# A two-layer graph network on one core: node windows 40 wide in place of 64

## The diff under test

The window is 40 wide in place of 64 in both loops. The number of passes, the widest span divided by the window plus one, was a shift by 6 and is now a multiplication by 52429 and a shift by 21. The PSUM tiles `psA` and `psV` keep their size, and only the leading columns of each are used.

```diff
-LOGW = 6
-W = 1 << LOGW
+W = 40
+OVER_W, BITS = 52429, 21
...
-nc.vector.tensor_scalar(npass[0:1, 0:1], npass[0:1, 0:1], LOGW, None, ALU.logical_shift_right).then_inc(pass_step, 1)
+nc.vector.tensor_scalar(npass[0:1, 0:1], npass[0:1, 0:1], float(OVER_W), None, ALU.mult).then_inc(pass_step, 1)
 dve.wait_ge(pass_step, 3)
+nc.vector.tensor_scalar(npass[0:1, 0:1], npass[0:1, 0:1], BITS, None, ALU.logical_shift_right).then_inc(pass_step, 1)
+dve.wait_ge(pass_step, 4)
 nc.vector.tensor_scalar(npass[0:1, 0:1], npass[0:1, 0:1], 1.0, None, ALU.add).then_inc(pass_step, 1)
-dve.wait_ge(pass_step, 4)
+dve.wait_ge(pass_step, 5)
...
-psA = ps("psA1", [P, BANKS, 2 * NB * W])
-psV = ps("psV1", [P, 2, OCT * 2 * W])
+psA = ps("psA1", [P, BANKS, GE])
+psV = ps("psV1", [P, 2, GE])
...
-ins = nc.tensor.matmul(psV[:, c, :], V[:, n, :], A[:, c, n, :, :].rearrange("p o w -> p (o w)"),
+ins = nc.tensor.matmul(psV[:, c, 0:2 * OCT * W], V[:, n, :], A[:, c, n, :, :].rearrange("p o w -> p (o w)"),
...
-                     psA[:, q % BANKS, :].rearrange("p (u b w) -> p b u w", u=2, b=NB),
+                     psA[:, q % BANKS, 0:2 * NB * W].rearrange("p (u b w) -> p b u w", u=2, b=NB),
```

More of the change, by code:

```diff
@@ L58, in gnn @@
     FAR = 2.0 ** 20
+    assert all(v * OVER_W >> BITS == v // W for v in range(NP)) and NP * OVER_W < 2 ** 31
     assert NT % (2 * CH) == 0 and 7 * MG * GE // 2 <= NP and NGRP % MP == 0 and D == P and ITERS >= 3 and NCH >= 8
@@ L996, in sum_edges @@
                 idxs = sb("idxs1", [P, GPL, GT], i32)
-                psA = ps("psA1", [P, BANKS, 2 * NB * W])
-                psV = ps("psV1", [P, 2, OCT * 2 * W])
+                psA = ps("psA1", [P, BANKS, GE])
+                psV = ps("psV1", [P, 2, GE])
+                assert 2 * NB * W <= GE and OCT * 2 * W <= GE
                 psK = ps("psK1", [P, GE])
```

## The computation

```python
dst = (12500 * uniform(400000) ** 2.0).astype(int32)      # then sorted
h = relu(layernorm(x))
# layer 0
msg = relu(concat([h[src], h[dst], w[:, None]]) @ W1 + b1) @ W2 + b2
agg = segment_max(msg, dst)                               # 0 where a node has no edge
x = x + relu(concat([h, agg]) @ U1 + c1) @ U2 + c2
h = relu(layernorm(x))
# layer 1: 8 relations, each a combination of 4 bases
proj = einsum('ni,rio->nro', h, (w_comp @ weight).reshape(8, 128, 128))
x = x + relu(h @ root + segment_sum(proj[src, type], dst) + bias)
```

## The kernel as it stood

| | |
|---|---|
| timed runs, median of 3 | 8195.1 us (8191.52 to 8199.02) |
| span of the profiled execution | 9683.0 us |
| its first edge loop, first to last gather issued | 87.2 to 4951.2 us |
| its second edge loop, first to last gather issued | 5084.2 to 9616.9 us |
| busy: TensorE / VectorE / ScalarE / GpSimd | 6106.0 / 3925.0 / 911.4 / 6065.9 us |
| mean granted TensorE clock | 0.739 |

### Profiler output for the unedited kernel

The page is one execution under the profiler, slowest core; times in us unless marked ns, Lnnn a source line. Parts: engine busy times, 40 slices in busy tenths (PEclk is TensorE's granted clock), DMA queues, the critical chain, the costliest instruction groups (busy, mean ns, idle before and its releaser), DMA issues. The chain is left out here.

```text
span 9683.0 us, 98708 instructions
## 1 busy us (share of the span) xinstructions
PE 6106.0 (63%) x23786; PEld 4063.2 (42%) x23786; DVE 3925.0 (41%) x6979; ACT 911.4 (9%) x1485; POOL 6065.9 (63%) x6297
## 2 busy tenths in 40 slices
PE   5777777777777777777774455555455555544555
PEld 4444544445444444544453333333333333333333
DVE  4444444444444444444452333333333333333333
ACT  3111111111111111111131000000000000000001
POOL 4666666666666666666646666666666666666664
PEclk7777777777777778777886666666667666766677
DMA  5222222222332233323231111111111111111112
GB/s 153 80 80 81 79 81 80 80 81 79 81 80 80 79 81 81 81 79 81 79 98 43 47 46 46 47 46 47 47 45 47 46 46 47 46 47 47 46 47 61
DMA packets 517379, 646.42 MB, mean 67 GB/s; under 512 B 213282, under 2 KB 340458, under 8 KB 516948
## 3 DMA queue, kind: packets, MB, share of 16 engines
q0 software_dynamic: 200704, 411.44, 16.6%
q1 hardware_dynamic: 303844, 227.85, 8.5%
q10 hardware_dynamic: 12768, 6.42, 0.2%
HBM read 617.04 MB, written 28.13 MB: 67 GB/s over the span
## 5 line engine op out<-in xcount | busy, mean ns | idle before, releaser
L554 POOL DMA_INDIRECT G<-p_tab,idxs x3136 | 3069.7, 979 | 1796.7 <-issue 876.1
L1064 POOL DMA_INDIRECT hT<-h_tab,idxs x3136 | 2966.3, 946 | 1575.1 <-issue 925.8
L1105 PE MATMUL psA<-S,hT 128*128 128x256 f32 x3136 | 1013.3, 460 | 1059.5 <-issue 1050.9
L1105 PE MATMUL psA<-hT 128*128 128x256 f32 x3136 | 958.5, 436 | 1093.6 <-issue 1088.0
L665 DVE TENSOR_TENSOR_SCAN R<-mk,R,psM 128x512 f32<-128x512 bf16 x784 | 998.5, 1274 | 1329.0 <-remote 693.1
L601 PE MATMUL psE<-E,O 128*128 128x64 f32 x6272 | 1014.9, 316 | 555.9 <-DVE E L676 402.5
L589 PE MATMUL psM<-Z,w 128*128 128x512 f32 x1568 | 1050.3, 758 | 427.7 <-ACT Z L642 379.5
L1105 PEld LDWEIGHTS psA<-S,hT 128*128 128x128 f32 x3136 | 729.2, 234 | 1346.2 <-issue 1240.9
L1105 PEld LDWEIGHTS psA<-hT 128*128 128x128 f32 x3136 | 679.6, 218 | 1376.9 <-issue 1299.2
L601 PEld LDWEIGHTS psE<-E,O 128*128 128x128 f32 x6272 | 959.9, 234 | 632.4 <-DVE E L676 455.1
L585 PE MATMUL psZ<-oh,Qw 65*128 65x512 f32 x1568 | 974.3, 706 | 33.1 <-issue 21.7
(11 more groups left out here) (87 smaller groups left out, 3256.5 us busy)
## 6 DMA issues: line engine op xcount, KB each, us to landing
mk<-marks SPq DMA_DIRECT2D x392, 256.0 KB
G<-p_tab,idxs POOLq DMA_INDIRECT x3136
pl<-marks SPq DMA_DIRECT2D x392, 128.0 KB
hT<-h_tab,idxs POOLq DMA_INDIRECT x3136
Qw<-q_tab SPq DMA_DIRECT2D x784, 32.0 KB
xa<-in_x SPq DMA_DIRECT2D x28, 448.0 KB, 6.7
p_tab<-pr SPq DMA_DIRECT2D x14, 448.0 KB, 3.2
idxs<-in_src_cols SPq DMA_DIRECT2D x392, 8.0 KB
```

The lines of the kernel that those rows point to most:

```text
L554: pool.indirect_dma_start(G[:, r, j, :], None, p_tab, bass.IndirectOffsetOnAxis(ap=idxs[:, s, j:j + 1], axis=0)).then_inc(gathered[r], 16)
L1064: pool.indirect_dma_start(G[:, s, j, :], None, h2_tab, bass.IndirectOffsetOnAxis(ap=idxs[:, s, j:j + 1], axis=0)).then_inc(l1_gathered[q], 16)
L1105: ins = nc.tensor.matmul(psA[:, b, u * NB * W:(u + 1) * NB * W], G[:, 2 * q + u, j, :], S[q // 2 % 2][:, q % 2, u * GT + j, :, :].rearrang ...
```

## Expected

GpSimd's row gathers were taken to bound both edge loops, at 7838 of 8195 us. Less 7 us for the second loop's drain and 5 us for E's stretching of first-loop gathers, the forecast was 8183 us, range 8145 to 8201.

## Timing with the edit

Run time stayed within half a per cent, down by 0.26%.

The changed kernel takes 8171.8 us (median of 8 runs, 8162.4 to 8179.3) against 8192.7 us (8 runs, 8190.3 to 8199.0): ratio 0.9974, 95% interval 0.9965 to 0.9982, so 20.9 us less.

The account below looks back on a forecast made before the run.

Parts of the forecast that it names:

- within 0.2%: Whole kernel: time within 0.2% of the unchanged kernel, chance 0.56, against 0.38 for faster by over 0.2% and 0.06 slower.
- both loops are bounded by the gathers, and other work made shorter is waited for by nobody: Both edge loops: GpSimd's gathers, about 1.25 us each, keep number and size; work shortened under them saves nothing in mid-loop.
- the shorter drain: After the second loop's last gather: four pairs and two base products, at 40/64 of the columns, give back 7 us.
- a shorter pick mask E stretches the gathers less: First loop: gathers beginning with E took 1.25 us, not 0.95; a third shorter E saves up to 34, counted 5 us.
- a bound of 34 us: First loop: the most a third shorter E might save, of at most 103 us of gather stretching.
- The slower way: Both loops: a group spanning over 39 nodes forces a second pass, some 16,100 us; slower had chance 0.06.

## Looking back

### Why the prediction was right in direction and mostly in mechanism, and where a term missed

The prediction was 8183 us with a range of 8145 to 8201; 8171.8 us was measured. It held "within 0.2%" likelier (0.56) than faster (0.38); the gain was 0.26% (0.18 to 0.35%), so by the median the likeliest class missed, though the interval reaches into it.

**The main cause, outright.** GpSimd's row gathers set the pace of both edge loops. In the first loop a gather that begins while VectorE builds the pick mask E from two SBUF inputs is held until E ends, and the narrower E (416 to 316 ns) ends sooner. With E alone put back to 64, and all else left at 40, the kernel took 8188.4 us: that alone loses 16.7 of the 20.9 us won. With E's lane numbers read from PSUM it took 8155.8 us at width 40 and 8155.2 us at width 64: the width costs only through the second SBUF input.

**Step: both loops are bounded by the gathers, and other work made shorter is waited for by nobody.** Right where that work does not hold the gathers themselves. The second loop's VectorE work fell by a quarter between its first and last gather, from 1593.3 to 1182.9 us (unchanged kernel, then changed; columns: stretch, us, then busy us of PE, PEld, DVE, ACT, POOL, granted clock, DMA share, GB/s), yet the loop took 3920.3 us before and 3921.0 us after:

```profile
4212.00:8132.00 3920.00, 2427.77 (x7149) 1764.80 (x7150) 1593.27 (x2532) 255.75 (x416) 2964.47 (x3135) 0.79 0.19 53
```

```profile
4193.00:8115.00 3922.00, 1853.26 (x7153) 1654.86 (x7153) 1182.88 (x2532) 193.84 (x417) 2966.00 (x3136) 0.69 0.21 53
```

**Step: the shorter drain, the work left after the second loop's last gather, gives 7 us.** Right in kind, too large: 3.9 us between the traces. The prediction let four pairs of groups be summed after the last gather. When nothing else pauses, one is left: its sum went from 6.27 to 4.60 us and the two base products from 3.60 and 3.70 to 2.56 and 2.42 us, 4.0 us together. In the unchanged kernel:

```profile
8140.25 6.27 PE L1105 MATMUL psA<-S,hT 128*128 128x256 f32 x16 [7.12 <-DMA hT<-h_tab,idxs]
8146.36 3.60 PE L1113 MATMUL psV<-A,V 128*128 128x512 f32 x8
8150.65 3.70 PE L1113 MATMUL psV<-A,V 128*128 128x512 f32 x8 [0.69 <-ACT A L1152]
```

Narrowing the second loop alone measured 8188.0 against 8192.9 us, ratio 0.9994 (0.9985 to 1.0003), an interval that includes no gain.

**Step: a shorter pick mask E stretches the gathers less, counted at 5 us.** That E's width costs through the gathers was right; this is the term that was mis-sized. It measured 16.7 us by the mask alone put back, and the whole first loop gave 20.5 us between the traces (from 4004.3 to 3983.8 us). The prediction had a bound of 34 us and threw most of it away, because the gathers' busy and issue time of 7838 us seemed to leave no room in 8195 us. That argument failed: the 7838 us already held the stretched gathers, and the trace that they come from names only 876.1 and 925.8 us of its idle time as issue, beside its pauses. In an execution of 8192.4 us the same two sums are 3033.3 + 952.1 + 2965.5 + 942.4 = 7893 us, and the loops, by their first and last gathers, leave 268 us to everything else, not 357. E shrank by 24%, not by a third. That the forecast of 8183 us came within 11 us owes something to luck: this term was some 12 to 15 us too small, and the drain 3 us too large.

**What the prediction did not see: the one-hot holds gathers as well.** The one-hot is the mask, 512 edges long, that VectorE makes for each group from the edges' places in the window; it comes soon after E. Sorting the gathers between 200 and 4050 us by the VectorE operation that was running 0.1 us after their start, and adding up their stretch over the median of 0.947 us (held: over 0.96 us):

| kernel | under E, us (held of met) | under the one-hot, us (held of met) | all, us |
|---|---|---|---|
| before | 10.4 (83 of 133) | 39.8 (302 of 479) | 47.9 |
| all at 40 but E, at 64 | 25.9 (194 of 260) | 20.1 (156 of 306) | 44.5 |
| changed | 17.8 (203 of 278) | 11.8 (100 of 213) | 28.2 |
| first loop alone narrow | 19.6 (211 of 287) | 14.9 (113 of 253) | 33.9 |
| changed, E's lane numbers in PSUM | 6.0 (88 of 259) | 13.5 (97 of 232) | 17.6 |
| the same with E 64 wide | 4.1 (62 of 280) | 11.5 (100 of 253) | 13.8 |

Each row is one traced execution; the third and fourth have the same first loop and differ by 5.7 us. Narrowing everything but E changes which of the two meets the gathers and hardly the sum (47.9 to 44.5 us); narrowing E then takes 16.3 us off it, half from E's own holds and half from the one-hot's. So it is not that E's own holds simply shrank from before to after: they rose from 10.4 to 17.8 us, while the one-hot's fell from 39.8 to 11.8. The sum and its dependence on E's width are shown. Why the operations fall at other moments is not settled. With E as long (0.41 us) but reading from PSUM, the one-hot's holds were 11.5 in place of 20.1 us, which points to E's holding of gathers, and not its length, as what moves them; no run took the one-hot's holds away.

The Trainium skill, in "SBUF — State Buffer", section "Who interferes with whom", states that a VectorE instruction with two SBUF inputs contends with a GpSimd instruction that reads SBUF, through a shared read interface. The same page of the Trainium skill, in its "Summary: rules for kernel authors", has the one of the two that is issued second wait until the first is done. The traces agree for a gather that comes second: one that begins 0.05 us after a 0.41 us E takes 0.22 us longer, one after a 0.31 us E 0.15 us, and both end about 0.82 us after E. They do not agree for an E that comes second, which lasts 0.41 or 0.31 us within a gather as elsewhere, and leaves a gather that began 0.05 us before it at 0.95 us. The section "Who interferes with whom" of the Trainium skill's "SBUF — State Buffer" counts tensor_scalar among the operations that can take the shared ports, when its operands meet certain conditions; the one-hot is one, and the holds under it agree, though no run here varied it.

**The slower way, a second pass of both loops for a group wider than 39 nodes.** It did not happen: VectorE ran 6980 instructions against 6979, the one added being the extra step of the division.

### What to carry to other kernels

Where GpSimd issues gathers back to back and sets the pace, look at what VectorE's operations with two SBUF inputs cost it before what they save elsewhere: in this kernel moving one input of a 0.3 us operation to PSUM gained about 15 us on top of the change (35.4 us under the unchanged kernel timed beside it, against 20.9), more than windows 24 columns narrower in the whole second loop (4.9 us, within the noise). Compare the mean and the median of the bounding engine's instruction in each stage: 967 against 947 ns in the first loop of the unchanged kernel, 946 against 947 in its second, said that only the first had something to win. And where the profiled execution is much longer than the timed run, don't argue from what its sums leave over; bound a term by its own rows, or by an execution that is as long as the timed one.

### What the runs showed of the hardware that had not been expected

E holds a gather only at its start: an E that began 0.05 us or more after it left it at 0.95 us. The one-hot meets it at a second moment too, and there the gather can hold the one-hot. A one-hot that begins about 0.5 us into a gather lasts 0.67 us in place of 0.47 (medians; 37 cases in the changed kernel that met neither operation at the gather's start), and one that begins 0.4 us into it lengthens the gather by some 0.05 us (15 cases). In the changed kernel:

```profile
482.20 0.95 POOL L555 DMA_INDIRECT G<-p_tab,idxs  x1 [0.30 <-issue]
482.26 0.31 DVE L677 TENSOR_TENSOR E<-lane,relL 128x160 f32<-128x160 f32 x1
...
482.72 0.67 DVE L656 TENSOR_SCALAR oh<-pl,place 40x512 f32<-40x512 bf16 x1
```

TensorE's granted clock, a mean over its two levels of 1.2 and 2.4 GHz, fell as its work got narrower: from 0.79 to 0.69 in the second loop, in the two rows of that loop above. The relation sums, with 160 columns in place of 256, took 415 and 464 ns in the mean against 466 and 542 ns, 11 and 14% less for 37.5% fewer columns; the lower clock accounts for a part of that at most, as 160/256 times 0.79/0.69 would still be 28% less (an estimate). It cost nothing here, as the second loop was no longer for it (3921.0 against 3920.3 us).

The gathers' own pace differed between executions of one kind of work: the median gather took 944 ns in the traced execution with the second loop alone narrowed, and 947 ns in the others. Over 6272 gathers 3 ns are 19 us, about as much as the whole effect of the change; the two loops of that execution were 13 us shorter together than those of the unchanged kernel (3998.2 and 3913.3 against 4004.3 and 3920.3 us), so single runs cannot settle a difference of this size.
